# Attention rows normalised, transposed and copied by pairs of blocks

### What is the reference?

```python
xn = layernorm(x)
q, k, v = (heads(xn @ W.T) for W in (Wq, Wk, Wv))       # 16 heads of 8
scores = einsum('bhsd,bhswd->bhsw', q, kw) / hd ** 0.5  # kw, vw: the 64 last keys, values
attn = softmax(where(valid, scores, -inf))
out = einsum('bhsw,bhswd->bhsd', attn, vw)              # <- the rows of this change
s = out.transpose(0, 2, 1, 3).reshape(B, S, D) @ Wo.T
g = silu(ffn(xn))                                       # routed experts + a shared one
x + s * g
```

### What was edited?

`values` writes heads in natural order through a strided output, the two value banks become one tensor of two, and a pair of blocks gets one reciprocal (32 columns), one normalise (256 columns), two transposes into the second value bank with one signal, and two copies of 64x128. The sums stay one for each block. The first bank waits for the sum and the reciprocal of the block before it in that bank, the second for the copy of the rows. `o_sum` and `o_norm` move into a free stretch of `work`.

```diff
@@ -172,17 +172,21 @@
                       for at in (4 * SEQ, 6 * SEQ))
         o_t, z_t = (work[:, n * SEQ:(n + 1) * SEQ] for n in range(2))
         y_out = work[:, 2 * SEQ:3 * SEQ].rearrange("p (t d) -> p t d", d=D)
-        o_sum = sb("o_sum", [P, HEADS, HD], f32)
-        o_norm = [sb(f"o_norm{p}", [P, D], f32) for p in range(2)]
-
-        bank = [ctx.enter_context(nc.psum_tensor(f"bank{n}", [P, SEQ], f32)) for n in range(8)]
+        o_sum = work[:, 3 * SEQ:3 * SEQ + 2 * D].rearrange("p (n h d) -> p n h d", n=2, d=HD)
+        o_norm = work[:, 3 * SEQ + 2 * D:4 * SEQ].rearrange("p (n e) -> p n e", n=2)
+
+        bank = [ctx.enter_context(nc.psum_tensor(f"bank{n}", [P, SEQ], f32)) for n in range(4)]
+        value_banks = ctx.enter_context(nc.psum_tensor("value_banks", [P, 2 * SEQ], f32))
+        bank += [value_banks[:, n * SEQ:(n + 1) * SEQ] for n in range(2)]
+        bank += [ctx.enter_context(nc.psum_tensor(f"bank{n}", [P, SEQ], f32)) for n in (6, 7)]
 
         ps_g, ps_u, ps_c, ps_y, ps_m = bank[0:2], bank[2:4], bank[4:6], bank[6], bank[7]
 
         FIRST_BANKS, FIRST_LOGITS, FIRST_GATES = [ps_m, ps_g[0], ps_g[1], ps_u[1]], ps_c[0], ps_y
 
         ps_s, ps_pv, ps_o, ps_mx = bank[0:SBANKS], bank[4:6], bank[6], bank[7]
-        o_rec = [ps[:, HEADS * VC:HEADS * VC + HEADS] for ps in ps_pv]
+        o_rec = ps_pv[1][:, HEADS * VC:HEADS * VC + 2 * HEADS]
+        value_pair = value_banks[:, :].rearrange("p (n w) -> p n w", n=2)[:, :, 0:HEADS * VC].rearrange("p n (h c) -> p n h c", c=VC)
 
 
         x_in = [sem(f"x_in{b}") for b in range(BATCH)]
@@ -713,23 +717,22 @@
                     act.wait_ge(shift_ok, n + 1)
                     wait(act, plo_ok, n - PBUFS + 1)
                     nc.scalar.activation(prob[at][:, :], ps_s[at][:, :], ACT.Exp).then_inc(prob_ok, 1)
-                if not (first and j < O_LAG - 1):
-                    o_copy(b, j - O_LAG + 1)
+                if (j - O_LAG + 1) % 2 == 1 and not (first and j < O_LAG - 1):
+                    rows_out(b, (j - O_LAG + 1) // 2)
                 for h in range(HALVES):
                     n, at = (b * BLOCKS + j) * HALVES + h, (j * HALVES + h) % PBUFS
                     act.wait_ge(prob_ok, n + 1)
                     wait(act, pv_ok, n - PBUFS + 1)
                     nc.scalar.copy(p_hi[at], prob[at][:, :]).then_inc(phi_ok, 1)
 
-            def o_copy(b, j):
-
-                act.wait_ge(ot_ok, b * BLOCKS + j + 1)
-                if j % 2 == 0:
-                    wait(act, att_ok, (b - 1) * TILES + j // 2 + 1)
-                at = j % BLOCKS * BLK
+            def rows_out(b, t):
+
+                act.wait_ge(ot_ok, b * TILES + t + 1)
+                at = t % TILES * P
                 for h in range(2):
                     rows = slice(h * BLK, (h + 1) * BLK)
-                    last = nc.scalar.copy(o_t[rows, at:at + BLK], ps_pv[j % 2][rows, rows])
+                    last = nc.scalar.copy(o_t[rows, at:at + P].rearrange("p (n q) -> p n q", n=2),
+                                          ps_pv[1][rows, 0:2 * P].rearrange("p (n q) -> p n q", n=2)[:, :, rows])
                 last.then_inc(otc_ok, 1)
 
             def seq(b, first):
@@ -738,8 +741,8 @@
             seq(0, True)
             with act.Fori(1, BATCH) as b:
                 seq(b, False)
-            for j in range(BLOCKS - O_LAG + 1, BLOCKS):
-                o_copy(BATCH - 1, j)
+            for t in range((BLOCKS - O_LAG + 1) // 2, TILES):
+                rows_out(BATCH - 1, t)
 
 
         @block.vector
@@ -1022,24 +1025,23 @@
                 nc.vector.tensor_tensor(nm[k % 2][LO_ROW:LO_ROW + HALF_ROWS, :], nm_f[k % 2][0:HALF_ROWS, :],
                                         nm[k % 2][0:HALF_ROWS, :], ALU.subtract).then_inc(nm_ok, 1)
 
-            def denominator(j, p):
-                wait(dve, onorm_ok, j)
+            def denominators(q):
+                wait(dve, onorm_ok, q)
+                dve.wait_ge(pv_ok, 2 * HALVES * (q + 1))
+                nc.vector.reciprocal(o_rec.rearrange("p (n h) -> p n h", n=2), value_pair[:, :, :, VC - 1]).then_inc(orec_ok, 1)
+
+            def value_sum(j, p, q):
                 dve.wait_ge(pv_ok, HALVES * (j + 1))
-                o = ps_pv[p][:, 0:HEADS * VC].rearrange("p (h c) -> p h c", c=VC)
-                nc.vector.reciprocal(o_rec[p], o[:, :, VC - 1]).then_inc(orec_ok, 1)
-
-            def value_sum(j, p):
-                o = ps_pv[p][:, 0:HEADS * VC].rearrange("p (h c) -> p h c", c=VC)
-                nc.vector.tensor_reduce(o_sum[:, :, :], o[:, :, 0:PARTS * HD].rearrange("p h (n d) -> p h d n", n=PARTS),
+                wait(dve, onorm_ok, q)
+                nc.vector.tensor_reduce(o_sum[:, p, :, :], value_pair[:, p, :, 0:PARTS * HD].rearrange("p h (n d) -> p h d n", n=PARTS),
                                         AX.X, ALU.add).then_inc(osum_ok, 1)
 
-            def normalise(j, p):
-                dve.wait_ge(osum_ok, j + 1)
-                dve.wait_ge(orec_ok, j + 1)
-                wait(dve, ot_ok, j - 1)
-                nc.vector.tensor_tensor(o_norm[p][:, :].rearrange("p (h a d) -> p a h d", h=2, d=HD),
-                                        o_sum[:, :, :].rearrange("p (a h) d -> p a h d", h=2),
-                                        o_rec[p].rearrange("p (a h) -> p a h", h=2).unsqueeze(3).to_broadcast([P, HEADS // 2, 2, HD]),
+            def normalise(q):
+                dve.wait_ge(osum_ok, 2 * (q + 1))
+                dve.wait_ge(orec_ok, q + 1)
+                wait(dve, ot_ok, q)
+                nc.vector.tensor_tensor(o_norm.rearrange("p n (h d) -> p (n h) d", d=HD), o_sum.rearrange("p n h d -> p (n h) d"),
+                                        o_rec.unsqueeze(2).to_broadcast([P, 2 * HEADS, HD]),
                                         ALU.mult).then_inc(onorm_ok, 1)
 
             def gated(b, t):
@@ -1061,13 +1063,15 @@
                 if not tail:
                     for h in range(HALVES):
                         row_max(j, k, h)
+                q = b * TILES + (k - PV_LAG) // 2
                 if rows:
-                    denominator(m, p)
-                    value_sum(m, p)
+                    if p == 1:
+                        denominators(q)
+                    value_sum(m, p, q)
                 if not tail:
                     minus_max(j, k)
-                if rows:
-                    normalise(m, p)
+                if rows and p == 1:
+                    normalise(q)
                 if not (first and k < OUT_LAG) and not (tail and k >= OUT_LAG):
                     out_b, t = b if k >= OUT_LAG else b - 1, (k - OUT_LAG) % BLOCKS // 2
                     if k % 2 == 0:
@@ -1282,30 +1286,36 @@
                                   start=False, stop=True, skip_group_check=True)
                     last.then_inc(shift_ok, 1)
 
-            def values(b, j, m):
+            def values(b, j, m, q):
 
                 u, p = j // UNIT_BLOCKS, j % 2
                 if j % UNIT_BLOCKS == 0:
                     pe.wait_ge(v_in[u], 16 * (b + 1))
-                wait(pe, otc_ok, m - 1)
+                if p == 0:
+                    wait(pe, osum_ok, m - 1)
+                    wait(pe, orec_ok, q)
+                else:
+                    wait(pe, otc_ok, q)
                 for h in range(HALVES):
                     at = (j * HALVES + h) % PBUFS
                     pe.wait_ge(plo_ok, m * HALVES + h + 1)
                     for pr in range(PAIRS):
                         pos = h * POS + 2 * pr
-                        dst = ps_pv[p][:, pos * VC:(pos + 2) * VC]
-                        v = v_win[u][:, j % 2, j % UNIT_BLOCKS // 2, pos * VC:(pos + 2) * VC]
+                        dst = ps_pv[p][:, 0:HEADS * VC].rearrange("p (o a c) -> p a o c", o=2, c=VC)[:, pos // 2, :, :]
+                        v = v_win[u][:, j % 2, j % UNIT_BLOCKS // 2, pos * VC:(pos + 2) * VC].rearrange("p (o c) -> p o c", o=2)
                         cols = slice(pr * P, (pr + 1) * P)
                         mm(dst, p_hi[at][:, cols], v, start=True, stop=False)
                         last = mm(dst, p_lo[at][:, cols], v, start=False, stop=True)
                     last.then_inc(pv_ok, 1)
 
-            def rows_transpose(m, p):
-                pe.wait_ge(onorm_ok, m + 1)
-                nc.tensor.transpose(ps_pv[p][:, 0:P], o_norm[p][:, :], ident[:, :]).then_inc(ot_ok, 1)
+            def rows_transpose(q):
+                pe.wait_ge(onorm_ok, q + 1)
+                for n in range(2):
+                    last = nc.tensor.transpose(ps_pv[1][:, n * P:(n + 1) * P], o_norm[:, n, :], ident[:, :])
+                last.then_inc(ot_ok, 1)
 
             def project_out(b, t):
-                pe.wait_ge(otc_ok, b * BLOCKS + 2 * t + 2)
+                pe.wait_ge(otc_ok, b * TILES + t + 1)
                 wait(pe, y_done, b * TILES + t)
                 mm(ps_o[:, 0:P], wo_t[:, :], o_t[:, t * P:(t + 1) * P], start=True, stop=True).then_inc(att_ok, 1)
 
```

(6 more changed lines are left out.)

### What did one profiled run look like?

One profiled execution on the slowest core, in us unless ns is written; L12 is line 12 of the kernel. 1 busy time (PEld: TensorE's weight loads), 2 busy tenths in 40 slices (PEclk: granted clock), 3 DMA queues, 4 the chain that ended last, 5 costly groups with the idle time before them and its releaser, 6 DMA issues.

```text
span 429.2 us, 15367 instructions
## 1 busy us (share of the span) xinstructions
PE 397.1 (93%) x5438; PEld 318.4 (74%) x5503; DVE 330.3 (77%) x857; ACT 299.4 (70%) x626; POOL 303.2 (71%) x282
## 2 busy tenths in 40 slices
PE   5888999999979999999989898889999999999996
PEld 5566677777757787777757687778888888888873
DVE  6597666569895655655545698889999999999993
ACT  3633565655536667687645689779998989898993
POOL 5506988755647977677746688678888888888883
PEclk9899999999998999999989999999999999999999
DMA  9950222200001565637985256648484939383600
GB/s 205 213 83 0 73 66 84 59 23 2 0 1 47 148 190 157 192 111 222 206 264 171 63 124 123 106 108 158 99 162 94 165 83 173 85 174 79 133 12 20
DMA packets 57312, 48.08 MB, mean 112 GB/s; under 512 B 14400, under 2 KB 53696, under 8 KB 55744
## 3 DMA queue, kind: packets, MB, share of 16 engines
q1 hardware_dynamic: 57280, 47.68, 47.8%
HBM read 24.85 MB, written 22.81 MB: 111 GB/s over the span
## 4 chain that ended last, share of the span: by engine, by line
PE 76%; DVE 7%; issue 5%; POOL 4%; ACT 3%; DMA 2%; SPq 1%; POOLq 0%; ACTq 0%; DVEq 0%
PE bank L1094 11%; PE bank L1281 11%; PE bank L1095 11%; PE bank L1096 11%; PE bank L1267 9%; PE bank L1265 4%; PE bank L1299 3%; PE bank L1300 3%; PE bank L1201 3%; PE bank L1310 2%; PE bank L1274 2%; PE bank L1113 2%; DMA q_scr<-qk_part 1%; POOL h_lo L525 1%; PE bank L1305 1%
## 5 line engine op out<-in xcount | busy, mean ns | idle before, releaser
L525 POOL TENSOR_TENSOR h_lo<-hid,h_hi 128x512 fp32r<-128x512 f32 x72 | 93.4, 1299 | 72.7 <-ACT h_hi L678 53.2
L1010 DVE TRANSPOSE_TENSOR_REDUCE mx<-bank 128x16 f32<-128x512 f32 x128 | 84.1, 695 | 4.6 <-PE bank L1267 2.3
L561 POOL TENSOR_TENSOR work<-sil,work 128x512 f16<-128x512 f32 x64 | 72.9, 1161 | 18.5 <-ACT work L722 9.4
L561 POOL TENSOR_TENSOR work<-hid,work 128x512 f16<-128x512 f32 x64 | 72.9, 1161 | 17.9 <-ACT work L722 12.0
L966 DVE TENSOR_TENSOR sil<-sil,bank 128x512 f32<-128x512 f32 x64 | 43.9, 685 | 47.0 <-PE bank L1096 41.7
L673 ACT ACTIVATE sil<-bank 128x512 f32<-128x512 f32 x72 | 43.0, 598 | 47.7 <-PE bank L1096 47.1
L1281 PE MATMUL bank<-nm_f,head_row 128*128 128x32 bf16 x2048 | 60.9, 176 | 0.0
L1281 PEld LDWEIGHTS bank<-nm_f,head_row 128*128 128x128 bf16 x2048 | 55.9, 96 | 0.5
L678 ACT CAST h_hi<-hid 128x512 fp32r<-128x512 f32 x72 | 44.2, 613 | 9.7 <-DVE hid L969 8.2
L969 DVE TENSOR_TENSOR hid<-sil,bank 128x512 f32<-128x512 f32 x64 | 43.9, 686 | 4.0 <-PE bank L1201 1.8
L715 ACT ACTIVATE hid<-bank 128x512 f32<-128x512 f32 x64 | 34.7, 595 | 9.6 <-PE bank L1281 7.7
(11 more groups left out here) (219 smaller groups left out, 1022.9 us busy)
## 6 DMA issues: line engine op xcount, KB each, us to landing
v_win<-v_scr SPq DMA_DIRECT2D x16, 400.0 KB, 3.2
q_stack<-q_scr SPq DMA_DIRECT2D x16, 384.0 KB, 7.5
k_stack<-k_scr SPq DMA_DIRECT2D x8, 480.0 KB, 5.9
shared<-k_scr SPq DMA_DIRECT2D x8, 480.0 KB, 5.6
v_scr<-v_tok SPq DMA_DIRECT2D x8, 400.0 KB, 2.5
q_scr<-qk_part SPq DMA_DIRECT2D x16, 192.0 KB, 2.4
x_all<-in_L_attn_x SPq DMA_DIRECT2D x8, 256.0 KB, 3.5
q_scr<-qk_part SPq DMA_DIRECT2D x16, 128.0 KB, 2.3
```

What stands on the lines that cost most here:

```text
L525: nc.gpsimd.tensor_tensor(h_lo[h][:, :], hid[h][:, :], h_hi[h][:, :].bitcast(f32), ALU.subtract).then_inc(hlo_ok, 1)
L561: nc.gpsimd.tensor_tensor(p_lo[k], prob[k][:, :], p_hi[k], ALU.subtract).then_inc(plo_ok, 1)
L1010: nc.vector.tensor_reduce(mx[k % 2][:, h * 2 * POS:(h + 1) * 2 * POS], ps_s[(k * HALVES + h) % SBANKS][:, :].rearrange("p (n q) -> p n q", ...
```

### What were the times without the change?

| what | value |
|---|---|
| runs | 429.64, 432.21, 431.96 us; median 431.96 |
| profiled execution | 430.95 us, its span 429.2 us, clock 0.988 |
| busy share of the span | PE 93%, DVE 77%, ACT 70%, POOL 71% |
| busy in 352 to 369 us, of 17.00 us | PE 16.57, DVE 16.46, ACT 15.32, POOL 14.05 |
| ScalarE copy of the rows, 64x64 (L732) | 203 ns, two for each block |
| one step of VectorE (354.55 to 357.27 us) | 2.72 us |

### Did it help?

About level: a run takes 0.44% more time than it did.

| what | before | changed |
|---|---|---|
| median of 22 runs each | 431.33 us | 433.05 us |
| ratio, 95% interval | | 1.0044 [1.0026, 1.0062] |
| span of the profiled execution | 429.2 us | 431.0 us |
| busy in 369 to 386 us, of 17.00 us: PE, DVE, ACT, POOL | 16.15, 16.42, 15.52, 14.08 | 16.72, 16.45, 14.43, 13.59 |

The changed kernel is 0.4% slower, some 1.9 us (the medians themselves are 1.7 apart). First the changed VectorE, two steps of it, in the timeline (start us, duration us, instruction). It answers to the earlier trace rows.

The account below looks back on a forecast made before the run. VectorE was taken to bound the attention stage: 5.8 us saved, 2.5 lost to a wait, at most 3.4 back, about 6.7, of which 5.5 counted as TensorE is near its limit; likeliest 426.5 us, 8 in 10 between 421.5 and 431.5.

Parts of the forecast that it names:

- VectorE's issue intervals set the step: Attention stage, 64 blocks, one every 2.72 us: VectorE, busy 16.46 of 17 us, was taken to set the step.
- Net 0.18 us a pair on VectorE: One reciprocal and one normalise fewer save 0.34 us; wider remaining ones cost 0.14 and 0.02; 5.8 us over 32 pairs.
- The copies take 0.25 us less a pair, off the path: ScalarE's four 64x64 row copies become two of 64x128, perhaps 0.25 us less a pair, not affecting the time.
- Both row transposes in the step with the residual give up to 0.11 us back: The other step gets its transpose of the maxima up to 0.11 us sooner, at most 3.4 us back.
- The other side: Longer copies delay odd blocks' value product, uneven steps: TensorE waits 0.2 us a pair more, 436 us; over 1% slower 0.10.
- Light and heavy steps on VectorE: Within the 436 us case: paired work makes light and heavy steps that TensorE can't even out.

### Why was the prediction wrong?

The forecast was 5.5 us less; the kernel took 1.9 us more.

**The main cause.** The attention step is not set by VectorE but by two cycles through TensorE and ScalarE, one of them through GpSimd as well. The second spans two blocks, so the even blocks have one of their own: exponentials, row copies, casts, GpSimd's low part of the probabilities, value product, subtraction of the maxima (shift), exponentials two blocks later. The change gathers the copies of a pair in the even block. There they took 0.42 us and now take 0.53, though for the pair they fell from 0.84 to 0.53. Hardly anything overlaps those 0.11 us: TensorE waits for GpSimd in the second half of the even block's value product, the step with that product (the odd step) goes from 2.714 to 2.804 us, a batch of eight blocks from 22.00 to 22.29, the kernel from 431.33 to 433.05. With the copies cut to 64x16 (0.34 us) the changed kernel took 428.76 us (21.86 a batch), and with GpSimd's subtraction cut to half its columns, copies untouched, 428.34 (21.92 a batch); these are 0.9961 and 0.9975 of the kernel before as run beside them, and the changed kernel is 1.0044 of it.

**"VectorE's issue intervals set the step": this step failed.** VectorE was back to back, 16.46 of 17 us busy, with starts that added up to the step of 2.72 us. But that was a second engine filling the same time. Without its reciprocals, 4 to 5 us less for VectorE net of what the neighbouring instructions took back, the kernel before took 430.49 us, ratio 0.9995 [0.9971, 1.0020], with the same 22.00 us a batch. The busy share says little of such room: it fell only from 16.46 to 16.29 of 17 us. The changed trace alone told it too: in even steps the transpose of the maxima comes 0.19 us earlier and the next scores come no sooner, 0.05 us after the first exponential ends. The chain of waits of the kernel before (352 to 358 us) had pointed there, with TensorE's lines alone and none of VectorE's:

```profile
by line: PE bank L1281 33.0%; PE bank L1267 21.0%; PE bank L1299 9.5%; PE bank L1300 8.7%; PE bank L1265 8.4%; PE bank L1274 6.2%; PE bank L1310 5.3%; PE bank L1305 3.6%; PE bank L1314 2.6%; issue 2.2%
```

VectorE was not far off, though. With GpSimd's subtraction halved in the kernel before, two of the eight steps of a batch end on VectorE's maxima. The Trainium skill, "Perfetto Trace Analysis", section "Identifying the Most-Contended Engine", says: "Use **occupancy** (time spent executing slices) to identify the bottleneck engine". By that rule VectorE, at 97% in the stage, would be it (TensorE's weight loads, by which the section judges TensorE, are at 86%), and the run without reciprocals shows that here it isn't.

**"Net 0.18 us a pair on VectorE": mis-sized.** Measured, two reciprocals and two normalises of 0.68 us became 0.57, so 0.11. The normalise of 256 columns was estimated well, 0.33 us from start to start. The reciprocal was not: its 16 columns more were priced like a multiply's, at 0.02 us, and cost about 0.10. And the instructions left alone grew: the sum that no longer follows a reciprocal by 0.04 us, the negated maxima by 0.02 each, so 0.04 us a pair remain. This had no weight in the time.

**"The copies take 0.25 us less a pair, off the path": the size held, the place did not.** They take 0.31 us less a pair, and they are on the path, by the way over casts and GpSimd, where what counts is the even block alone: 0.11 us more. This is the term that turned the sign. What had to be asked was not how much work ScalarE has in a pair but how much stands between one block's exponentials and its casts.

**"Both row transposes in the step with the residual give up to 0.11 us back": it happened and paid nothing.** With no transposed rows to make in the even steps, TensorE reaches the transpose of the maxima 0.19 us earlier there, and then waits for the exponential.

**The other side, "the longer copies delay the value product of the odd blocks", TensorE waits 0.2 us more a pair, 436 us:** the sum was off, as 0.2 us in 32 pairs are 6.4 us, 438 and not 436; a pair took 0.09 us more. The longer copies were the right suspect, by another path. The direct wait for the bank of the values is there, the first half of an odd block's value product comes 0.05 us later (0.97 and not 0.92 us into the step), but the shift only 0.01. The wait that costs is in the even block's product, over GpSimd: 0.35 us between its halves and not 0.25. With GpSimd's subtraction halved the direct wait does hold the even steps at 2.71 us, where they take 2.68 with the short copies. Light and heavy steps on VectorE (2.46 and 3.06 us) cost nothing that shows: with GpSimd's subtraction halved in both kernels, the changed one took 428.34 us (0.9975 [0.9944, 1.0005] of before, 21.92 a batch) and the kernel before 429.06 (0.9983 [0.9958, 1.0007], 21.95 a batch).

**What was added as a check.** A spare ScalarE copy that delays the casts by 0.15 us, put in the even blocks of the kernel before, cost 0.57% [0.35, 0.80]; in all blocks 1.04% [0.62, 1.45], but with steady pairs of 5.55 and 5.56 us, so parallel cycles there. In the two steps after a batch's turn the added work of the odd blocks does cost, 0.14 us a batch, which a single length of a cycle doesn't tell. The turn itself, a step of 3.14 us in place of 2.71, was not looked into; it is an odd step and grew with the others, to 3.23. Whether a layout that spreads the pair's copies over both blocks would turn the change into a gain was not tried; the nearest run to it, the changed kernel with copies of 64x16, came out 0.4% [0.1, 0.65] under the kernel before, with part of the copying left out.

### What carries over to other kernels?

In a software pipeline two engines can both be busy over 95% of the time; before pricing a saving on one, find the gap that ends last at each hand-over and follow it round until it comes back to the same engine, counting how many iterations it spans. A cycle over two iterations has one copy for each parity, so gathering two small pieces of work into one of them can lengthen it although the total falls. The place for such a piece would be where no cycle passes, or behind the instruction that others wait for; that was not tried here.

### What did the runs show of the hardware?

- The reciprocal on VectorE took 233 ns for 16 columns and 334 ns for 32, 6.3 ns a column; the normalise (multiply) 265 ns for 128 and 411 for 256, 1.1 ns a column. The Trainium skill, "VectorE: DVE Perf Modes", section "First, the fixed hardware budget", says that the reciprocal is an iterative divide with a repeat count of 8. The trace agrees in kind: a column costs 5.5 times that of the multiply here.
- What an instruction holds VectorE went with the one before it: the sum of the values (128x384 to 128x128) reached the next start in 0.41 us behind a reciprocal, and in 0.45 us or more behind the maxima, in the changed kernel and in the kernel without reciprocals alike.
- A row copy on ScalarE took 163 ns for 64x16, 203 for 64x64 and 257 for 64x128: most of it doesn't depend on the columns, so one copy of twice the width is 0.05 us longer and saves 0.15.
- Hand-overs are steady: 0.05 us from the end of ScalarE's exponential or VectorE's maxima to TensorE's waiting weight load in all eight traces, and from GpSimd's end in the five where the load waits for it; 0.16 us from the end of ScalarE's cast to GpSimd's start where GpSimd had been idle.
